# Attention layers of a graph network: the targets' terms summed by TensorE in 8 columns instead of by VectorE from 24

## Chip, cores and metric

One core of a Trainium2 chip runs the whole program in one launch. The metric is the device time of that launch in microseconds. Before the change it is 19,590.88 us, the median of three runs (19,589.14 to 19,596.62).

## The reference

The program is a stack of graph layers on 12,500 nodes and 212,500 edges: a graph convolution, a hyperbolic layer, three attention layers and two relational layers. The change is in the attention layers:

```python
def gat_layer(x, src, dst, W, a_src, a_dst, b):
    h = (x @ W).reshape(N, H, C)                 # H = 8 heads of C = 8
    alpha_s = jnp.einsum('nhc,hc->nh', h, a_src)
    alpha_d = jnp.einsum('nhc,hc->nh', h, a_dst)
    e = jax.nn.leaky_relu(alpha_s[src] + alpha_d[dst], NEG_SLOPE)
    m = jax.ops.segment_max(e, dst, num_segments=N)
    ex = jnp.exp(e - m[dst])
    denom = jax.ops.segment_sum(ex, dst, num_segments=N)
    alpha = ex / (denom[dst] + 1e-16)
    out = jax.ops.segment_sum(h[src] * alpha[:, :, None], dst, num_segments=N)
    return out.reshape(N, H * C) + b
```

The part at hand is `alpha_d[dst]`, eight numbers for each edge, and its sum with `alpha_s[src]`.

## The kernel before

Edges are sorted by target and padded to 1,664 columns of 128. A chunk is K = 8 such columns, 1,024 edges, and a layer has 208 chunks. `edges_attention` (L1662) handles them in one loop. Each engine has a list of steps with a lead: in turn t a step with lead n works on chunk t + n. `rounds` (L128) writes four turns into one loop body and jumps back behind it. Between engines there are only semaphores; on an engine the order is that of its list.

GpSimd gathers the source rows (`alpha_s` and h) of an edge by indirect DMA (L1724). ScalarE casts indices, computes the 0/1 member tiles (L1753, L1761) and exponentials (L1766). SyncE loads masks and positions.

TensorE's list is at L1941, and a turn has, in this order:

- `turn_logits`, lead 2 (L1917): 8 transposes of the logits, 128x8 to 8x128, into `ps_log`; waits for the leaky logits.
- `read_dst`, lead 3 (L1908): `alpha_d[dst]`. Since edges are sorted, the targets of a column of 128 edges lie in two neighbouring blocks of nodes (w = 0, 1), whose number is in a register. The 0/1 tile `memberT` is the stationary operand. The table `gat_here` holds each float32 as three bf16 parts (n = 0, 1, 2) of 8 heads, and all 24 columns are moved at once; the two blocks are accumulated in PSUM. This makes 8 x 2 = 16 matmuls of 24 columns.
- `product(0)`, lead 1 (L1939): messages by member tile, for columns 0 to 3 of a chunk. It is float32 and is recorded as 8 matmuls.
- `turn_maxima`, lead 2 (L1926, L1929): turns the maxima back; waits for VectorE's `shift_down` (L1856).
- `product(1)`, lead 1 (L1939): columns 4 to 7.

VectorE's list is at L1889. It has the eight additions `add(0)` to `add(7)` (L1884) of a chunk's products to a window of the sums in SBUF; each waits for the one before, and `add(0)` and `add(4)` wait for product(0) and product(1). Other steps are put between them: `of_targets` (L1807) adds the three parts, a reduction of 128x192 to 128x64 from PSUM; `logits` (L1813) adds `alpha_s`; `leaky_logits` (L1819); `arguments` (L1803); `tops_of` (L1797); `messages` (L1824); the two scans for running maxima (L1834, L1845); `shift_by` (L1851), `shift_down` (L1856), `rescale` (L1865) and `turned_ones` (L1789, L1791), which makes `memberT`. The semaphore `step_a` counts the steps from the reduction to the leaky logits.

The hyperbolic stage ahead of these layers has a lookup of the same kind (L1503), with three matmuls, one for each bf16 part, on one stationary tile:

```python
own = g.here[:, ds(regs[k], 1), :, :].rearrange("p o a d -> p (o a) d")
for n in range(3):
    last = nc.tensor.matmul(ps_src[:, k, :], memberT[:, q % 2, k, :], own[:, n, :],
                            start=n == 0, stop=n == 2)
```

Of the kernel before, what the change touches and what calls it, by code (L numbers as in the profile page):

```python
# [20 lines left out]
N, E, D = 12500, 212500, 64  # L21
H = 8
R = 65
RT = R + 2
K = 8
# [1636 lines left out]
def edges_attention(nc, g, name):  # L1662
# [4 lines left out]
    with Phase(nc, name) as ph:  # L1667
# [28 lines left out]
        dst_v = ps_dst[:, 0:3 * K * H].rearrange("p (k c) -> p k c", k=K)  # L1696
        top_v = ps_top[:, 0:K * H].rearrange("p (k h) -> p k h", k=K)
        log_flat = ps_log[0:H, :, :].rearrange("p k e -> p (k e)")
        with nc.Block() as block:
# [74 lines left out]
            def _(dve):  # L1774
# [30 lines left out]
                def of_targets(c, q, i):  # L1805
                    dve.wait_ge(dst_at, ready(c))
                    v.tensor_reduce(leaky[:, q % 2], dst_v.rearrange("p k (n h) -> p k h n", n=3), AX.X, ALU.add  # L1807
                                    ).then_inc(step_a, 1)

                def logits(c, q, i):  # L1810
                    dve.wait_ge(step_a, c * 2 + 1)
                    dve.wait_ge(got[q], 16 * K * (i + 1))
                    v.tensor_tensor(leaky[:, q % 2], leaky[:, q % 2], from_src[:, q, :, D:D + H], ALU.add  # L1813
                                    ).then_inc(step_a, 1)

                def leaky_logits(c, q, i):
                    one = leaky[:, q % 2].rearrange("p k h -> p (k h)")
                    dve.wait_ge(step_a, c * 2 + 2)
                    v.scalar_tensor_tensor(one, one, LRELU, one, ALU.mult, ALU.max).then_inc(logit, 1)  # L1819
# [69 lines left out]
                rounds(dve, [(windows, 0), (own_window, 1), (add(0), 0), (of_targets, 2), (add(1), 0), (logits, 2), (add(2), 0),  # L1889
# [5 lines left out]
            def _(pe):  # L1895
# [4 lines left out]
                def read_dst(c, q, i):  # L1900
                    regs = bases(nc, ENG.PE, g.base_tile, c, top=NB - 1)
                    pe.wait_ge(turned, ready(c))
                    pe.wait_ge(logit, free1(c))
                    alone(pe, mark_p)
                    for k in range(K):
                        own = g.gat_here[:, ds(regs[k], 2), :, :]
                        for w in range(2):
                            last = nc.tensor.matmul(dst_v[:, k, :], memberT[:, q % 2, w, k, :],  # L1908
                                                    own[:, w, :, :].rearrange("p n h -> p (n h)"),
                                                    start=w == 0, stop=w == 1)  # L1910
                    last.then_inc(dst_at, 1)
# [559 lines left out]
```

## Time and profile before

| | |
|---|---|
| Median of 3 runs | 19,590.88 us |
| Profiled execution: time / span | 19,596.62 / 19,594.9 us |
| PE (TensorE matmul) busy | 12,015.1 us (61%), 80,127 instructions |
| PEld (weight load) busy | 9,243.8 us (47%), 80,128 |
| DVE (VectorE) busy | 13,565.4 us (69%), 32,706 |
| ACT (ScalarE) busy | 5,957.2 us (30%) |
| POOL (GpSimd) busy | 11,354.9 us (58%) |
| Mean granted TensorE clock | 0.632 of full speed |

Times are microseconds unless marked ns. Busy shares are averages over stages of different make, so a single one says little on a stage. PE and PEld overlap: a matmul's weight load may run under the matmul ahead of it. Register, branch and semaphore instructions aren't counted as busy. In a row of the timeline come start, duration, engine, line, operation, output<-inputs and count; in brackets the idle time of the engine ahead of it and what ended it. A duration of several merged instructions is from the first start to the last end. Matmul ends are modelled.

### The profile page before, as it was taken

How to read it: one execution, taken by the hardware profiler on the slowest of the kernel's cores; microseconds unless marked ns; L12 is line 12 of the kernel's file. 1: busy time of each engine (PE TensorE's matmuls, PEld its weight loads, DVE VectorE, ACT ScalarE, POOL GpSimd, SP SyncE). 2: the span in 40 equal slices, each digit the busy share in tenths (PEclk: the TensorE clock that was granted, in tenths of full speed). 3: DMA queues.
4: the chain of work that ended last, by engine and by line, in shares of the span. 5: the costliest groups of instructions: out<-in, count | busy, mean ns of one | idle time of the engine just before them, and what ended most of it. 6: DMA issues, size and time to landing. Idle time of an engine off the chain costs nothing. (4 is left out here: it accounts for less than half of the span.)

```text
span 19594.9 us, 358855 instructions
## 1 busy us (share of the span) xinstructions
PE 12015.1 (61%) x80127; PEld 9243.8 (47%) x80128; DVE 13565.4 (69%) x32706; ACT 5957.2 (30%) x17808; POOL 11354.9 (58%) x11773
## 2 busy tenths in 40 slices
PE   3544338499995566665666656666587777763333
PEld 2322215366664455554555545555356666443332
DVE  4877769477776788887888878888655555543334
ACT  0111119155553233332333323333241111320000
POOL 0477750077774467773667637777207777147775
PEclk7555555577776566665666656666696666875555
DMA  5233334133344222222222222222492222751112
GB/s 187 65 94 94 94 81 123 46 103 103 103 103 71 59 53 54 54 53 46 53 53 53 53 45 54 53 53 54 124 372 54 52 53 53 279 206 26 26 26 46
DMA packets 1474195, 1652.50 MB, mean 84 GB/s; under 512 B 976448, under 2 KB 1080912, under 8 KB 1442002
## 3 DMA queue, kind: packets, MB, share of 16 engines
q1 hardware_dynamic: 1062709, 1057.28, 18.3%
q0 software_dynamic: 404480, 528.97, 14.1%
q10 hardware_dynamic: 6912, 65.18, 0.8%
q8 instruction: 37, 0.61, 0.0%
q14 instruction: 57, 0.46, 0.0%
HBM read 1028.20 MB, written 626.36 MB: 84 GB/s over the span
## 5 line engine op out<-in xcount | busy, mean ns | idle before, releaser
L1724 POOL DMA_INDIRECT gat_from_src<-gat_src_dram,gat_src_at x4992 | 4848.3, 971 | 2895.7 <-issue 1483.4
L2162 POOL DMA_INDIRECT rel_from_src<-typed_dram,rel_src_at x3328 | 3168.7, 952 | 2404.3 <-ACT rel_src_at L2176 1391.9
L1274 POOL DMA_INDIRECT all_node<-hyp_dst_dram,hyp_src_at x1768 | 1719.0, 972 | 1622.5 <-ACT hyp_src_at L1292 1091.9
L2292 PE MATMUL rel_ps_sum<-all_node,rel_msg 128*64 128x128 f32 x6656 | 1518.3, 404 | 1668.6 <-DVEq L2254 1639.6
L1939 PE MATMUL gat_ps_sum<-all_node,gat_msg 128*80 128x128 f32 x9984 | 2099.0, 378 | 44.6 <-DVE gat_msg L1824 6.1
L2292 PEld LDWEIGHTS rel_ps_sum<-all_node,rel_msg 128*64 128x64 f32 x6656 | 1214.1, 210 | 1920.5 <-DVEq L2254 1498.1
L1926 PE MATMUL gat_ps_top<-all_ident,gat_top 8*128 8x8 f32 x4992 | 616.6, 248 | 2365.0 <-DVE gat_sums L1865 2352.7
L1884 DVE TENSOR_TENSOR gat_sums<-gat_sums,gat_ps_sum 80x128 f32 x4992 | 1385.9, 278 | 832.4 <-issue 361.8
L776 POOL DMA_INDIRECT bucket_dram<-all_node,order_index x1664 | 1612.5, 969 | 531.4 <-issue 506.5
L1939 PEld LDWEIGHTS gat_ps_sum<-all_node,gat_msg 128*80 128x80 f32 x9984 | 1713.1, 218 | 112.6 <-issue 44.1
L1926 PEld LDWEIGHTS gat_ps_top<-all_ident,gat_top 8*128 8x128 f32 x4992 | 576.1, 214 | 2503.2 <-issue 2503.2
L1834 DVE TENSOR_TENSOR_SCAN gat_ps_log<-gat_masks,gat_carry,gat_ps_log 8x1024 f32<-8x1024 bf16 x624 | 1461.0, 2341 | 97.9 <-PE gat_ps_log L1917 95.6
L1753 ACT ACTIVATE gat_off<-all_iota,gat_edge 128x128 bf16<-128x128 bf16 x4992 | 1515.5, 386 | 0.0
L1845 DVE TENSOR_TENSOR_SCAN gat_top<-gat_masks,gat_ps_log 8x1024 f32<-8x1024 bf16 x624 | 1419.1, 2274 | 0.0
L2251 DVE TENSOR_TENSOR rel_sums<-rel_sums,rel_ps_sum 64x128 f32 x3328 | 919.4, 276 | 692.1 <-issue 510.6
L1917 PE MATMUL gat_ps_log<-all_ident,gat_leaky 128*8 128x128 f32 x4992 | 1163.8, 413 | 3.7 <-DVE gat_leaky L1819 3.7
L921 PE MATMUL order_ps_dst<-all_node 128*128 128x64 bf16 x4992 | 300.5, 240 | 1226.2 <-ACT all_node L801 1153.9
L2116 PE MATMUL typed_bank<-typed_w,typed_ft 64*128 64x512 f32 x3600 | 905.7, 586 | 106.3 <-ACT typed_res L2077 87.0
L1770 ACT ACTIVATE gat_shift<-gat_shift 8x1 f32<-8x1 f32 x624 | 126.2, 202 | 2467.6 <-DVE gat_shift L1856 2467.6
L921 PEld LDWEIGHTS order_ps_dst<-all_node 128*128 128x128 bf16 x4992 | 271.6, 129 | 1271.1 <-issue 922.9
L2043 DVE COPY typed_res<-typed_bank 128x512 f32<-128x512 f32 x800 | 516.8, 687 | 506.4 <-PE typed_bank L2116 444.8
L1917 PEld LDWEIGHTS gat_ps_log<-all_ident,gat_leaky 128*8 128x8 f32 x4992 | 622.3, 127 | 394.4 <-issue 44.8
(446 smaller groups left out, 26909.2 us busy)
## 6 DMA issues: line engine op xcount, KB each, us to landing
typed_dram<-typed_res SPq DMA_DIRECT2D x200, 2144.0 KB
gat_relrow<-in_rows_dram SPq DMA_DIRECT2D x624, 256.0 KB
all_node<-gcn_table_dram SPq DMA_DIRECT2D x1664, 48.0 KB
gat_from_src<-gat_src_dram,gat_src_at POOLq DMA_INDIRECT x4992
bucket_dram<-by_dst_zero ACTq DMA_DIRECT2D x48, 1326.0 KB
gsum_rec<-bucket_dram SPq DMA_DIRECT2D x221, 288.0 KB
all_node<-lo_rows_dram SPq DMA_DIRECT2D x221, 256.0 KB
rel_table<-inv_count_dram SPq DMA_DIRECT2D x1664, 32.5 KB
```

The lines of the kernel that those rows point to most:

```text
L776: nc.gpsimd.indirect_dma_start(g.bucket[:, :], bass.IndirectOffsetOnAxis(ap=index[:, q, k:k + 1], axis=0), rec[:, q, k, :], None).then_inc ...
L1274: nc.gpsimd.indirect_dma_start(from_dst[:, q, k, :], None, g.hyp_dst[:, :], bass.IndirectOffsetOnAxis(ap=src_at[:, q, k:k + 1], axis=0)).t ...
L1724: nc.gpsimd.indirect_dma_start(from_src[:, q, k, :], None, g.gat_src[:, :], bass.IndirectOffsetOnAxis(ap=src_at[:, q, k:k + 1], axis=0)).t ...
L1753: last = nc.scalar.activation(off[:, k, :], g.iota16[:, :], ACT.Abs, scale=-1.0, bias=edge[:, q, REL, k:k + 1])
L1834: v.tensor_tensor_scan(log_flat, masks[:, q, 0, :], log_flat, carry[:, 1 - s:2 - s], ALU.add, ALU.max).then_inc(step_b, 1)
L1845: v.tensor_tensor_scan(top[:, ::-1], masks[:, q, 1, ::-1], log_flat[:, ::-1], -BIG, ALU.add, ALU.max).then_inc(step_b, 1)
L1884: v.tensor_tensor(window, window, ps_sum[0:rows, k, :], ALU.add).then_inc(step_c, 1)
L1917: last = nc.tensor.transpose(ps_log[0:H, k, :], leaky[:, q % 2, k, :], g.ident[:, :])
L1926: nc.tensor.transpose(top_v[:, k, :], top[:, k * P:(k + 1) * P], g.ident[0:H, 0:H])
L1939: last = nc.tensor.matmul(ps_sum[0:rows, k, :], msg[:, q % 2, k, :], member[:, q, k, :], start=True, stop=True)
L2162: nc.gpsimd.indirect_dma_start(from_src[:, q, k, :], None, g.typed[:, :], bass.IndirectOffsetOnAxis(ap=src_at[:, q, k:k + 1], axis=0)).the ...
L2292: last = nc.tensor.matmul(ps_sum[0:D, k, :], msg[:, q % 2, k, :], member[:, q, k, :], start=True, stop=True)
```

## The change

The three parts get matmuls of their own that accumulate in the same 8 columns of PSUM, so that `alpha_d[dst]` comes out of TensorE summed. The step `of_targets` with its reduction and wait is gone, and `logits` reads PSUM. The accumulation is now over blocks and parts.

```diff
--- before.py
+++ after.py
@@ -1693,7 +1693,7 @@
         off = ph.sb("off", [P, K, P], BF16)
         ps_log, ps_sum = (ph.ps(n, [P, K, P]) for n in ("ps_log", "ps_sum"))
         ps_dst, ps_top = ph.ps("ps_dst", [P, 512]), ph.ps("ps_top", [P, 512])
-        dst_v = ps_dst[:, 0:3 * K * H].rearrange("p (k c) -> p k c", k=K)
+        dst_v = ps_dst[:, 0:K * H].rearrange("p (k h) -> p k h", k=K)
         top_v = ps_top[:, 0:K * H].rearrange("p (k h) -> p k h", k=K)
         log_flat = ps_log[0:H, :, :].rearrange("p k e -> p (k e)")
         with nc.Block() as block:
@@ -1802,20 +1802,14 @@
                     dve.wait_ge(expo, free1(c))
                     v.tensor_tensor(arg[:, :, :], leaky[:, q % 2], top_v, ALU.subtract).then_inc(back_u, 1)
 
-                def of_targets(c, q, i):
+                def logits(c, q, i):
                     dve.wait_ge(dst_at, ready(c))
-                    v.tensor_reduce(leaky[:, q % 2], dst_v.rearrange("p k (n h) -> p k h n", n=3), AX.X, ALU.add
-                                    ).then_inc(step_a, 1)
-
-                def logits(c, q, i):
-                    dve.wait_ge(step_a, c * 2 + 1)
                     dve.wait_ge(got[q], 16 * K * (i + 1))
-                    v.tensor_tensor(leaky[:, q % 2], leaky[:, q % 2], from_src[:, q, :, D:D + H], ALU.add
-                                    ).then_inc(step_a, 1)
+                    v.tensor_tensor(leaky[:, q % 2], dst_v, from_src[:, q, :, D:D + H], ALU.add).then_inc(step_a, 1)
 
                 def leaky_logits(c, q, i):
                     one = leaky[:, q % 2].rearrange("p k h -> p (k h)")
-                    dve.wait_ge(step_a, c * 2 + 2)
+                    dve.wait_ge(step_a, c + 1)
                     v.scalar_tensor_tensor(one, one, LRELU, one, ALU.mult, ALU.max).then_inc(logit, 1)
 
                 def messages(c, q, i):
@@ -1886,7 +1880,7 @@
                             dve.wait_ge(step_c, c * K + k + 1)
                             dve.sem_inc(added, 1)
                     return step
-                rounds(dve, [(windows, 0), (own_window, 1), (add(0), 0), (of_targets, 2), (add(1), 0), (logits, 2), (add(2), 0),
+                rounds(dve, [(windows, 0), (own_window, 1), (add(0), 0), (add(1), 0), (logits, 2), (add(2), 0),
                              (leaky_logits, 2), (arguments, 1), (add(3), 0), (add(4), 0), (add(5), 0), (tops_of, 1),
                              (messages, 1), (maxima_so_far, 2), (carry_on, 2), (maxima, 2), (add(6), 0), (shift_by, 2),
                              (add(7), 0), (shift_down, 2), (rescale, 1), (turned_ones, 4)])
@@ -1905,9 +1899,9 @@
                     for k in range(K):
                         own = g.gat_here[:, ds(regs[k], 2), :, :]
                         for w in range(2):
-                            last = nc.tensor.matmul(dst_v[:, k, :], memberT[:, q % 2, w, k, :],
-                                                    own[:, w, :, :].rearrange("p n h -> p (n h)"),
-                                                    start=w == 0, stop=w == 1)
+                            for n in range(3):
+                                last = nc.tensor.matmul(dst_v[:, k, :], memberT[:, q % 2, w, k, :], own[:, w, n, :],
+                                                        start=w + n == 0, stop=w + n == 3)
                     last.then_inc(dst_at, 1)
 
                 def turn_logits(c, q, i):
```

Since the file is six lines shorter there, later lines move: `read_dst` is L1903, the additions L1878, the leaky logits L1813, product L1933, turn_maxima L1920 and turn_logits L1911 in the new one.

How TensorE's instructions stand in the loop body, first of the present kernel (from the transposes to the next turn_maxima; `gat_ps_log`, `gat_ps_dst`, `gat_ps_sum` and `gat_ps_top` are PSUM tiles, `again_gat_here` is the table; ISA is an instruction that computes an address from a register):

```order
L1917 MATMUL gat_ps_log<-all_ident,gat_leaky 8x128 x8
L148 ISA
L148 TENSOR_LOAD again_base_tile
L1902 REGISTER_ALU
L1908 ISA
L1908 MATMUL gat_ps_dst<-again_gat_here,gat_memberT 128x24
...
L1936 REGISTER_ALU
L1937 ISA
L1939 MATMUL gat_ps_sum<-all_node,gat_msg 80x128 x4
L1926 MATMUL gat_ps_top<-all_ident,gat_top 128x8 x8
```

The pair of ISA and MATMUL stands 16 times there. Then the same place of the changed kernel:

```order
L1911 MATMUL gat_ps_log<-all_ident,gat_leaky 8x128 x8
L148 ISA
L148 TENSOR_LOAD again_base_tile
L1896 REGISTER_ALU
L1903 ISA
L1903 MATMUL gat_ps_dst<-again_gat_here,gat_memberT 128x8
...
L1930 REGISTER_ALU
L1931 ISA
L1933 MATMUL gat_ps_sum<-all_node,gat_msg 80x128 x4
L1920 MATMUL gat_ps_top<-all_ident,gat_top 128x8 x8
```

Here the pair stands 48 times. Nothing else moved on TensorE; the loop body of four turns has 425 rows where it had 169. The hyperbolic stage's loop body has 395 in both.

VectorE at the head of a turn, before (`gat_sums` is the sum in SBUF, `gat_leaky` the logits):

```order
L1884 ISA
L1884 TENSOR_TENSOR gat_sums<-gat_sums,gat_ps_sum 80x128
L1806 REGISTER_ALU
L1807 TENSOR_REDUCE gat_leaky<-gat_ps_dst 128x64
L1880 REGISTER_ALU
L1884 ISA
L1884 TENSOR_TENSOR gat_sums<-gat_sums,gat_ps_sum 80x128
L1811 ISA
L1812 ISA
L1813 TENSOR_TENSOR gat_leaky<-gat_leaky,gat_from_src 128x64
```

and in the changed kernel:

```order
L1878 ISA
L1878 TENSOR_TENSOR gat_sums<-gat_sums,gat_ps_sum 80x128
L1874 REGISTER_ALU
L1878 ISA
L1878 TENSOR_TENSOR gat_sums<-gat_sums,gat_ps_sum 80x128
L1806 REGISTER_ALU
L1807 ISA
L1808 TENSOR_TENSOR gat_leaky<-gat_ps_dst,gat_from_src 128x64
```

The reduction is gone, additions 0 and 1 now stand next to each other, and the sum of the logits still stands behind addition 1.

## Rows read from the trace of the kernel before

**Rows 1.** The page, 40 slices: TensorE busy in tenths, granted clock in tenths.
```profile
PE   3544338499995566665666656666587777763333
...
PEclk7555555577776566665666656666696666875555
```

**Rows 2.** Waits, 7000 to 8000 us: waiter, releaser, total us, times, longest.
```profile
PE gat_ps_top L1926 <- DVE gat_sums L1865: 339.1, 90, 4.4
...
DVE gat_sums L1884 <- PE gat_ps_sum L1939: 40.0, 68, 0.7
...
DVE gat_ps_log L1834 <- PE gat_ps_log L1917: 11.4, 54, 0.3
```

**Rows 3.** Timeline, first turn of a loop body, and the turn_maxima at either end.
```profile
7504.13 0.99 PE L1926 MATMUL gat_ps_top<-all_ident,gat_top 8*128 8x8 f32 x8 [4.23 <-DVE gat_sums L1865]
...
7505.80 0.28 DVE L1884 TENSOR_TENSOR gat_sums<-gat_sums,gat_ps_sum 80x128 f32 x1 [1.08 <-issue]
...
7506.89 0.21 DVE L1819 SCALAR_TENSOR_TENSOR gat_leaky<-gat_leaky 128x64 f32<-128x64 f32 x1
...
7508.45 1.96 PEld L1908 LDWEIGHTS gat_ps_dst<-again_gat_here,gat_memberT 128*128 128x128 bf16 x16
...
7510.65 1.10 PE L1939 MATMUL gat_ps_sum<-all_node,gat_msg 128*80 128x128 f32 x8
...
7515.23 0.99 PE L1926 MATMUL gat_ps_top<-all_ident,gat_top 8*128 8x8 f32 x8 [3.49 <-DVE gat_sums L1865]
```

**Rows 4.** Timeline, the second turn.
```profile
7516.36 0.28 DVE L1884 TENSOR_TENSOR gat_sums<-gat_sums,gat_ps_sum 80x128 f32 x1 [0.46 <-issue]
...
7516.41 2.00 PE L1939 MATMUL gat_ps_sum<-all_node,gat_msg 128*80 128x128 f32 x8
...
7516.83 0.27 DVE L1884 TENSOR_TENSOR gat_sums<-gat_sums,gat_ps_sum 80x128 f32 x1
...
7518.20 1.92 PE L1917 MATMUL gat_ps_log<-all_ident,gat_leaky 128*8 128x128 f32 x8
...
7518.54 0.70 DVE L1884 TENSOR_TENSOR gat_sums<-gat_sums,gat_ps_sum 80x128 f32 x2 [0.49 <-PE gat_ps_sum L1939]
...
7519.70 1.19 PEld L1908 LDWEIGHTS gat_ps_dst<-again_gat_here,gat_memberT 128*128 128x128 bf16 x16
...
7520.15 2.34 DVE L1834 TENSOR_TENSOR_SCAN gat_ps_log<-gat_masks,gat_carry,gat_ps_log 8x1024 f32<-8x1024 bf16 x1 [0.18 <-PE gat_ps_log L1917]
```

**Rows 5.** Timeline, into the third turn, and addition 0 behind the jump.
```profile
7525.71 0.14 DVE L1856 TENSOR_SCALAR gat_shift<-gat_shift 8x1 f32<-8x1 f32 x1 [0.23 <-DVE gat_sums L1884]
...
7526.34 0.48 DVE L1791 TENSOR_SCALAR gat_memberT<-gat_relrow,gat_lane 128x1024 bf16<-128x1024 bf16 x1
...
7527.28 0.28 DVE L1884 TENSOR_TENSOR gat_sums<-gat_sums,gat_ps_sum 80x128 f32 x1 [0.46 <-issue]
...
7528.38 0.21 DVE L1819 SCALAR_TENSOR_TENSOR gat_leaky<-gat_leaky 128x64 f32<-128x64 f32 x1
...
7531.94 1.16 PE L1939 MATMUL gat_ps_sum<-all_node,gat_msg 128*80 128x128 f32 x8
...
7549.98 0.28 DVE L1884 TENSOR_TENSOR gat_sums<-gat_sums,gat_ps_sum 80x128 f32 x1 [1.07 <-issue]
```

**Rows 6.** Groups by line: reads of 128x64 or 128x192 on VectorE.
```profile
L1807 DVE TENSOR_REDUCE gat_leaky<-gat_ps_dst 128x64 f32<-128x192 f32 x624 | 215.6, 346 | 5.1 <-PE gat_ps_dst L1908 5.1
...
L1813 DVE TENSOR_TENSOR gat_leaky<-gat_leaky,gat_from_src 128x64 f32<-128x64 f32 x624 | 136.6, 219 | 0.2
...
L1797 DVE TENSOR_TENSOR gat_msg<-gat_ps_top,gat_edge 128x64 f32<-128x64 f32 x624 | 132.9, 213 | 0.0
```

**Rows 7.** Timeline, hyperbolic stage, weight loads of L1503.
```profile
4997.78 3.06 PEld L1503 LDWEIGHTS hyp_ps_src<-by_src_here,hyp_memberT 128*128 128x128 bf16 x24
```

**Rows 8.** Windows: PE, PEld, DVE, ACT, POOL busy us (count), granted clock, DMA share, GB/s.
```profile
7504.00:7508.00 4.00, 3.87 (x22) 3.30 (x23) 2.58 (x11) 0.64 (x3) 3.06 (x4) 0.50 0.44 101
7508.00:7512.00 4.00, 3.61 (x30) 2.68 (x27) 3.83 (x7) 3.33 (x10) 2.47 (x3) 0.97 0.18 27
```

## The prediction

> **What bounds the kernel now.** I read the page's forty slices first [rows 1]: TensorE is 50 to 70% busy in the stretch of the three attention layers, and its granted clock stands near 0.6, so mostly at the lower of its two levels (1.2 GHz; 1.0 in a row is 2.4). Only these layers are touched. Each runs 208 turns, one a chunk. So what matters is which loop of waits sets the length of a turn, and how far the edit is from it.
>
> The waits of one millisecond in the middle (90 turns) [rows 2] show that VectorE waits for TensorE twice a turn: 68 times ahead of addition 4 (for the matmuls of L1939) and 54 times ahead of the first scan (for the transposes of L1917), 51.4 us together or 0.57 a turn. TensorE waits 90 times, 3.8 us each, for the vector work that ends in L1856 before it starts turn_maxima (L1926). So neither engine is the bound alone; a loop through both is. The timeline shows it [rows 3, 4]: L1926 starts at 7504.13 and again at 7515.23. From L1926 (15.23) by way of product(1) (16.41) and the transposes (18.20) to the scan (20.15) is 4.92; from the scan to the end of L1856 (25.85) is 5.70 [rows 5]; the rest, some 0.4, is the hop back to TensorE. That is 11.0 us, the present length of a turn. The clearest figure for the whole is addition 0 of every fourth turn: 7505.80 and 7549.98 [rows 3, 5], so 44.18 us for four turns, 11.045 each.
>
> In this loop read_dst (L1908) does not occur. It runs behind the transposes, followed by product(0) and by the pause of 3.8 us that I called TensorE's wait. That pause is the cover for whatever the edit adds.
>
> **The vector side of the change.** Each of 624 turns loses one reduction of 346 ns [rows 6]. It stands between additions 0 and 1, and addition 1 must wait for addition 0's result anyway. With the reduction between them they start 0.47 apart (16.36, 16.83); additions 4 and 5, with nothing between, take 0.70 together, of which each is 0.28, so they start 0.42 apart [rows 4]. The reduction is thus worth 0.05 us a turn on VectorE's own clockwork, 0.35 at the very most (the addition not waiting at all). In the loop above it does not stand, and VectorE waits for TensorE right behind it, ahead of addition 4. So of the two bounds, 0 and 0.35 x 624 = 218 us, I take 0.05, and only where the path passes it. The added logits read PSUM where they read SBUF; the factor for the tops, which reads 128x64 from PSUM, takes 213 ns and the present logits from SBUF 219 [rows 6], so I cost that at nothing.
>
> **The tensor side.** A turn had 16 matmuls in read_dst, each behind one address instruction (the rows called ISA); now it has 48 of each. The question is the pace. In the hyperbolic stage the kernel has exactly this form, three matmuls in a row on one stationary tile, each with its address instruction: 24 weight loads in 3.06 us [rows 7], one per matmul though the tile is the same, (3.06 - 0.10) / 23 = 0.128 us each. They move 128 columns. The present read_dst moves 24 and takes 1.96 us for 16 [rows 3], (1.96 - 0.10) / 15 = 0.124, at the full clock (granted 0.97 in that stretch [rows 8]). So neither columns nor clock set the pace; the issue of three instructions does, and 8 columns won't be quicker. 32 more groups are 32 x 0.128 = 4.10 us a turn. Bounds: 0 (all behind the array's other work) and 4.10 us.
>
> The Trainium skill ("TensorE: Matmul & The Clock Gate", Back-to-back issue gap) has matmuls of 1 to 64 columns some 25 ns apart when the clock is high. By that, 32 more would be an estimated 0.8 us, wholly inside the pause, and the kernel would not get slower. The rows of the same form in this trace stand at 0.128 and the rule is for matmuls without an address instruction between them, so I give it a small chance.
>
> **What is late next.** 4.10 exceeds the pause of 3.8, and it also pushes product(0), on which the next turn's addition 0 waits. When issue of read_dst can start is set by the leaky logits, whose result the transposes ahead of it wait for: their end to the start of product(0) is 7507.10 to 7510.65 (3.55) and 7528.59 to 7531.94 (3.35) [rows 3, 5]. That the array is still busy with transposes doesn't matter: in the second turn the loads of L1908 come in 1.19 us for 16 [rows 4], since they had been issued ahead. So the new loop spans two turns:
> addition 0 to end of leaky logits: 1.30 and 1.31, less 0.05 each: 2.51 for two passes;
> leaky logits to product(0): 3.55 + 3.35 = 6.90, plus 2 x 4.10 = 8.20;
> product(0) to turn_maxima behind it on the array, at 1.2 GHz as product(1) to the transposes, 16.41 to 18.20: 1.79, twice 3.58;
> turn_maxima to scan: 4.92, twice 9.84;
> scan to end of L1856: 5.70, twice 11.40;
> to the end of L1791 (25.85 to 26.82): 0.97, twice 1.94;
> to addition 0: 0.46, and 1.07 in the turn behind the loop's jump back [rows 5]: 1.53.
> Sum for two passes, which are four turns: 45.90 us, 11.48 a turn. The present loop stays 44.18. The one-turn loop through read_dst alone (1.25 + 3.4 + 4.1 + 2.13, where 2.13 is product to addition, 16.41 to 18.54) is 10.9 and doesn't bind. Difference 45.90 - 44.18 = 1.72 for four turns. A layer has 52 such fours, three layers 156; the last three turns of each layer have no read_dst, so 153: 153 x 1.72 = 263 us. In each layer the very first read_dst is waited for with nothing behind it: 3 x 4.1 = 12 us. Together +275 us. The profiled execution has 19,594.9 us of span and 19,596.6 of time, so 19,872 for its like; it lay 5.7 above the median, which gives 19,866.
>
> Here the clock decides. product(0) took 1.10 us at 2.4 GHz in the first turn [rows 3]; I set it at 1.2. Why: the clock is high in the stretch behind product(1) and the transposes, where two long runs stand back to back (0.50 in 7504 to 7508, 0.97 in 7508 to 7512 [rows 8]), and product(0) comes there because read_dst is short. With read_dst at 6 us, product(0) lies some 5 us behind that run, and I expect the high stretch to be over.
>
> **The rivals.** (a) product(0) keeps the high clock. Then 1.79 becomes about 0.9, twice, and the two-turn loop is 44.1: the present loop binds again, only the 12 us of the starts are left: 19,603. For it: it holds the high clock there in the first turn now. Against: the gap grows from 2 to 6 us. Partly true, it pulls the forecast down in proportion.
> (b) Faster: TensorE's pause goes away, and its clock stays high through product(0), product(1) and the transposes. Then product(0) to turn_maxima is 0.9; product(1) takes 1.10 and addition 4 comes 0.13 behind it, so 1.18 + 1.23 from turn_maxima, and 1.43 more to the scan (18.54 to 20.15 less the wait of 0.18): 3.84 for 4.92. The loop is 45.90 - 1.78 - 2.16 = 41.96 for four turns, -2.22 x 153 + 12 = -328: 19,263. It decides from 0.43 us saved in each turn (1.72 / 4), which is what a fast product(0) alone gives; VectorE alone would need 44.18 less four times its 0.57 of waits and 0.05, 41.7, and doesn't forbid it. For it: the hyperbolic stage, with TensorE at 90%, has 0.7 in the slices [rows 1]. Against: there too it isn't 1.0, and product(1) is slow in the present turns whatever stood before it. The Trainium skill (same page, The HAM clock gate) says that the low clock is the idle state and that a busy engine is let out of it; by that rule this rival's time holds.
> (c) The added groups are nearly free (their pace that of the array, 16 in 1.19 us or less): 32 of them fit in the pause, time unchanged or up to 0.05 x 624 = 31 us less: 19,575 to 19,591.
> (d) The issue can't run ahead of the array: transposes end (4.92 behind turn_maxima), then 48 x 0.128 + 0.24 and product(0) 1.79: 13.1 a turn, +2.05 x 624 = 1280: 20,870. Against: the 1.19 row above.
> (e) TensorE's loop body grows from 169 to 425 rows in the written order (the largest present one, of the hyperbolic stage, has 395), and the jump back costs more. On VectorE a jump shows as 0.6 us (1.07 against 0.46). If TensorE had to wait 1 to 3 us per jump, 156 of them add 150 to 450: 20,020 to 20,320.
>
> **How the numbers follow.** Forecast 0.72 (its own range 19,790 to 19,930), (a) 0.08, (b) 0.05, (c) 0.05, (d) 0.03, (e) 0.07. The range takes the forecast, a product(0) that is fast in up to three quarters of the turns, and a cheap form of (e): 19,650 to 19,990. What can be told from no change is 0.2%, 39 us. Faster: (b) and a sliver of (c), 0.06. Within: (a) and (c), 0.11. Slower: the rest, 0.83.
>
> **What would show it.** L1903 (read_dst in the new file) with 29,952 matmuls and as many loads, 0.128 us apart, some 6 us a run. Addition 0 every fourth turn 45.9 us apart. TensorE's wait ahead of turn_maxima nearly gone, VectorE's wait ahead of addition 4 grown from 0.4 to over 1 us. product(0) at 1.8 to 2.0 us. The forecast falls if product(0) stays at 1.1 us, if four turns take 44.2 or less, or if the groups stand closer than 0.1 us.

## The result

The changed kernel takes 19,892.93 us (median of 4 runs, 19,887.24 to 19,895.66) against 19,593.75 us for the kernel before in the same session (19,589.14 to 19,601.04). The ratio is 1.0152, interval 1.0135 to 1.017: slower by 299 us. Forecast were +275 us and 19,866 us, in a range of 19,650 to 19,990.

The page of the changed kernel: TensorE's busy time, its forty slices, the granted clock in the slices, and the queue that fetches instructions.

```profile
PE 14629.5 (74%) x100095; PEld 11369.9 (57%) x100096; DVE 13457.3 (68%) x32082; ACT 5956.9 (30%) x17808; POOL 11319.2 (57%) x11773
...
PE   3443337599994999997999979999687777763333
...
PEclk7555555577776555555555555555596666875555
...
q8 instruction: 46, 0.75, 0.0%
```

In the attention layers TensorE went from mostly 5 or 6 tenths to 9, and the digit of the granted clock from 6 to 5 (both [rows 1] before). Between 7000 and 8000 us the granted clock was 0.65 and is 0.58, not far above the lower level of 0.50. So the engine is busy nearly all the time, and its clock is lower than before.

Waits of the changed kernel, 7000 to 8000 us: waiter, releaser, total us, times, longest.

```profile
DVE gat_sums L1878 <- PE gat_ps_sum L1933: 104.0, 112, 1.5
...
PEld gat_ps_top L1920 <- issue: 32.8, 87, 0.6
...
DVE gat_ps_log L1828 <- PE gat_ps_log L1911: 11.5, 55, 0.3
```

TensorE's own wait for VectorE ahead of turn_maxima, 339.1 us in [rows 2], is not in the list any more; ahead of the weight loads of turn_maxima 32.8 us are left of 359.0. VectorE's wait for the products went from 40.0 to 104.0 us. The wait ahead of the scan stayed.

The timeline of four turns, cut to the steps of the forecast's sum (start, duration, engine, line):

```profile
7504.77 0.71 DVE L1878 TENSOR_TENSOR gat_sums<-gat_sums,gat_ps_sum 80x128 f32 x2 [1.07 <-issue]
...
7505.82 0.21 DVE L1813 SCALAR_TENSOR_TENSOR gat_leaky<-gat_leaky 128x64 f32<-128x64 f32 x1
...
7507.61 5.80 PEld L1903 LDWEIGHTS gat_ps_dst<-again_gat_here,gat_memberT 128*128 128x128 bf16 x48
...
7513.64 1.99 PE L1933 MATMUL gat_ps_sum<-all_node,gat_msg 128*80 128x128 f32 x8
...
7515.56 1.02 PE L1920 MATMUL gat_ps_top<-all_ident,gat_top 8*128 8x8 f32 x8
...
7520.51 2.34 DVE L1828 TENSOR_TENSOR_SCAN gat_ps_log<-gat_masks,gat_carry,gat_ps_log 8x1024 f32<-8x1024 bf16 x1 [0.18 <-PE gat_ps_log L1911]
...
7526.06 0.14 DVE L1850 TENSOR_SCALAR gat_shift<-gat_shift 8x1 f32<-8x1 f32 x1 [0.23 <-DVE gat_sums L1878]
...
7526.69 0.48 DVE L1791 TENSOR_SCALAR gat_memberT<-gat_relrow,gat_lane 128x1024 bf16<-128x1024 bf16 x1
...
7527.62 0.70 DVE L1878 TENSOR_TENSOR gat_sums<-gat_sums,gat_ps_sum 80x128 f32 x2 [0.45 <-issue]
...
7528.66 0.21 DVE L1813 SCALAR_TENSOR_TENSOR gat_leaky<-gat_leaky 128x64 f32<-128x64 f32 x1
...
7536.28 1.99 PE L1933 MATMUL gat_ps_sum<-all_node,gat_msg 128*80 128x128 f32 x8
...
7538.20 1.02 PE L1920 MATMUL gat_ps_top<-all_ident,gat_top 8*128 8x8 f32 x8
...
7542.99 2.34 DVE L1828 TENSOR_TENSOR_SCAN gat_ps_log<-gat_masks,gat_carry,gat_ps_log 8x1024 f32<-8x1024 bf16 x1
...
7550.73 0.71 DVE L1878 TENSOR_TENSOR gat_sums<-gat_sums,gat_ps_sum 80x128 f32 x2 [1.06 <-issue]
```

Read as the two-turn loop: addition 0 at 7504.77, leaky logits done at 7506.03, product(0) at 7513.64 (7.61 later; 3.55 in [rows 3]), turn_maxima at 15.56, scan at 20.51, L1850 done at 26.20, L1791 done at 27.17, addition 0 at 27.62. And once more: leaky logits done 28.87, product(0) 36.28, turn_maxima 38.20, scan 42.99. Addition 0 behind the jump is at 7550.73, 45.96 us after the first; in [rows 3, 5] it was 44.18.

That is one stretch. From addition 0 of chunk 8 to that of chunk 200 in each layer, four turns take 46.083 us on average in the trace of the change and 44.238 before, 1.845 more. 153 times that is 282 us, and with the 12 us at the starts of the layers below it is 294 of the 299 us. So the loss lies in the length of the turn.

The first read_dst of a layer, with nothing beside it, and the vector instruction that waits for it (its wait in brackets); then that vector instruction in the trace of the kernel before:

```profile
6557.98 6.19 PEld L1903 LDWEIGHTS gat_ps_dst<-again_gat_here,gat_memberT 128*128 128x128 bf16 x48 [23.15 <-issue]
...
6564.29 0.22 DVE L1808 TENSOR_TENSOR gat_leaky<-gat_ps_dst,gat_from_src 128x64 f32<-128x64 f32 x1 [5.82 <-PE gat_ps_dst L1903]
```

```profile
6560.80 0.36 DVE L1807 TENSOR_REDUCE gat_leaky<-gat_ps_dst 128x64 f32<-128x192 f32 x1 [1.73 <-PE gat_ps_dst L1908]
```

48 loads in 6.19 us, (6.19 - 0.10) / 47 = 0.130 each; the wait is 5.82 us where it was 1.73.

### The profile page after: what moved, and what is told of

Its sections match the earlier page's. It is cut to its first block and busy times, and to the rows that moved or that the text cites. A ratio compares the mean times of both kernels' runs of the same rounds, so it can differ in the third digit from the quotient of the medians.

```text
span 19893.2 us, 417676 instructions
## 1 busy us (share of the span) xinstructions
PE 14629.5 (74%) x100095; PEld 11369.9 (57%) x100096; DVE 13457.3 (68%) x32082; ACT 5956.9 (30%) x17808; POOL 11319.2 (57%) x11773
## 5 line engine op out<-in xcount | busy, mean ns | idle before, releaser
L1903 PE MATMUL gat_ps_dst<-again_gat_here,gat_memberT 128*128 x29952 | 3011.5, 179 | 69.3 <-DVE gat_memberT L1791 68.1
L1903 PEld LDWEIGHTS gat_ps_dst<-again_gat_here,gat_memberT 128*128 128x128 bf16 x29952 | 2481.2, 103 | 705.1 <-issue 70.1
L1933 PE MATMUL gat_ps_sum<-all_node,gat_msg 128*80 128x128 f32 x9984 | 2484.8, 431 | 47.9 <-DVE gat_msg L1818 5.7
L1878 DVE TENSOR_TENSOR gat_sums<-gat_sums,gat_ps_sum 80x128 f32 x4992 | 1393.8, 279 | 1227.8 <-PE gat_ps_sum L1933 746.2
L1933 PEld LDWEIGHTS gat_ps_sum<-all_node,gat_msg 128*80 128x80 f32 x9984 | 2022.6, 251 | 110.1 <-issue 25.6
L1911 PE MATMUL gat_ps_log<-all_ident,gat_leaky 128*8 128x128 f32 x4992 | 1156.3, 411 | 1.7 <-DVE gat_leaky L1813 1.7
L1911 PEld LDWEIGHTS gat_ps_log<-all_ident,gat_leaky 128*8 128x8 f32 x4992 | 635.0, 128 | 371.7 <-issue 17.8
```

The source lines that it names most:

```text
L1878: v.tensor_tensor(window, window, ps_sum[0:rows, k, :], ALU.add).then_inc(step_c, 1)
L1911: last = nc.tensor.transpose(ps_log[0:H, k, :], leaky[:, q % 2, k, :], g.ident[:, :])
L1933: last = nc.tensor.matmul(ps_sum[0:rows, k, :], msg[:, q % 2, k, :], member[:, q, k, :], start=True, stop=True)
```

## The experiments

The length of a turn is taken from GpSimd's gathers, eight in each turn: their count between 7000 and 8000 us, so 8000 / count. It is good to some 0.02 us. The table has every run; ratios are against the kernel before on the same chip.

| run | median us | ratio (95% interval) | gathers in 1 ms | us a turn |
|---|---|---|---|---|
| before | 19,594 | | 726 | 11.02 |
| the change | 19,893 | 1.0152 (1.0135 to 1.017) | 695 | 11.51 |
| e1, tensor side alone | 19,948 | 1.0169 (1.0152 to 1.0186) | 693 | 11.54 |
| e2, vector side alone | 19,602 | 0.9993 (0.9984 to 1.0003) | 725 | 11.03 |
| e3, blocks at fixed places | 19,610 | 0.9998 (0.9989 to 1.0008) | 725 | 11.03 |
| e5, read_dst cut in two | 19,629 | 1.0009 (0.9999 to 1.0018) | 726 | 11.02 |
| e6, two parts of three | 19,586 | 0.9996 (0.9986 to 1.0006) | 726 | 11.02 |
| e7, 64 matmuls, 48 addresses | 19,905 | 1.0159 (1.0142 to 1.0176) | 694 | 11.53 |
| e8, 64 matmuls, 64 addresses | 20,798 | 1.0612 (1.0595 to 1.063) | 619 | 12.92 |
| f8, before with 8 filler matmuls | 19,358 | 0.9878 (0.9862 to 0.9895) | 751 | 10.65 |
| f16, before with 16 | 19,609 | 1.0009 (1.0 to 1.0019) | 723 | 11.07 |
| g1, f8 with the vector side | 19,354 | 0.9876 (0.986 to 0.9893) | 751 | 10.65 |

### The two sides of the change, each alone

e1 keeps the reduction and issues the 48 matmuls, each part into its own 8 of the 24 columns:

```diff
-                            last = nc.tensor.matmul(dst_v[:, k, :], memberT[:, q % 2, w, k, :],
-                                                    own[:, w, :, :].rearrange("p n h -> p (n h)"),
-                                                    start=w == 0, stop=w == 1)
+                            for n in range(3):
+                                last = nc.tensor.matmul(dst_v[:, k, n * H:(n + 1) * H], memberT[:, q % 2, w, k, :],
+                                                        own[:, w, n, :], start=w + n == 0, stop=w + n == 3)
```

> The kernel before with 48 matmuls of 8 columns in read_dst, each into its own 8 of the 24 columns, and the reduction on VectorE kept. Theory (two-turn loop through read_dst and product(0), the reduction worth 0.05 us a turn): as the changed kernel plus 2 x 0.05 per four turns, 15 us, so 19,905 to 19,915 us, four turns 46.2 us. Rival (the reduction counts with its full 346 ns, and the matmuls cost accordingly more): 216 us more than the changed kernel, 20,110. Rival (accumulating six matmuls into the same 8 columns is what costs): near the kernel before.

e2 is the changed kernel with one part of three:

```diff
-                            for n in range(3):
-                                last = nc.tensor.matmul(dst_v[:, k, :], memberT[:, q % 2, w, k, :], own[:, w, n, :],
-                                                        start=w + n == 0, stop=w + n == 3)
+                            last = nc.tensor.matmul(dst_v[:, k, :], memberT[:, q % 2, w, k, :], own[:, w, 0, :],
+                                                    start=w == 0, stop=w == 1)
```

> The changed kernel with only the first of the three bf16 parts read, so 16 matmuls of 8 columns, and no reduction; the targets' terms lack their two lower parts. Theory: the loop from turn_maxima through transposes and scans, in which the reduction isn't, sets the turn, so 19,560 to 19,600 us, within 0.2% of the kernel before; groups in read_dst still 0.128 us apart although they move 8 columns instead of 24. Rival (the reduction counts in full): 19,378.

One millisecond of e1, then of e2: PE, PEld, DVE, ACT, POOL busy us (count), granted clock, DMA share, GB/s.

```profile
7000.00:8000.00 1000.00, 991.46 (x7119) 815.27 (x7117) 808.15 (x1903) 362.26 (x1127) 668.23 (x693) 0.58 0.22 51
```

```profile
7000.00:8000.00 1000.00, 661.33 (x4538) 547.95 (x4536) 827.93 (x1907) 379.97 (x1183) 701.91 (x725) 0.59 0.23 54
```

The whole loss is on the tensor side: 1.0169 against 1.0152. The chip of e1 was a slower one (its kernel before took 19,616 us), so its 19,948 us is read against that: +332 us, 33 more than the change. 15 were expected, and the two intervals overlap widely; the 216 us of the rival are excluded. The traces are finer: measured as above, four turns take 46.175 us in e1 where the change has 46.083. The reduction thus costs 0.09 us in the two passes of the two-turn loop, where 0.10 was expected; over 153 that is 14 us. Alone, the vector side brings nothing that can be measured: 14 us less, interval -31 to +6. 725 against 726 gathers says the same. Its first read_dst of a layer, 16 matmuls of 8 columns, takes 2.09 us for the weight loads, as the kernel before with its 24 columns does: the number of columns doesn't set the pace, as expected.

### What in a group sets the pace

e3 takes the register out of the address, so its matmuls read other blocks than those of the edges' targets:

```diff
-                        own = g.gat_here[:, ds(regs[k], 2), :, :]
+                        own = g.gat_here[:, k:k + 2, :, :]
```

> The changed kernel with the table's blocks at fixed places instead of those in registers, so the 48 matmuls of read_dst have no address instruction; the values read are not those of the edges' targets. Theory (issue of address instruction, weight load and matmul sets the 0.128 us): groups stand 0.03 to 0.085 us apart, read_dst shrinks from 6.2 to 4 us or less, product(0) comes 2 us earlier, the loop of the kernel before binds again: 19,580 to 19,620 us. Rival (the weight load of 128 columns sets it, some 0.1 us each): spacing 0.10 to 0.11. Rival (something else on TensorE, as the accumulation): spacing stays 0.128, 19,893.

The timeline of e3, the 48 loads of read_dst and the product(0) behind them, then the loads of the first read_dst of a layer:

```profile
7506.37 1.59 PEld L1903 LDWEIGHTS gat_ps_dst<-again_gat_here,gat_memberT 128*128 128x128 bf16 x48
...
7507.91 1.97 PE L1933 MATMUL gat_ps_sum<-all_node,gat_msg 128*80 128x128 f32 x8
```

```profile
6548.00 1.36 PEld L1903 LDWEIGHTS gat_ps_dst<-again_gat_here,gat_memberT 128*128 128x128 bf16 x48 [22.99 <-issue]
```

All 48 loads come in 1.59 us, product(0) directly behind, and the time is that of the kernel before. They stand (1.59 - 0.10) / 47 = 0.032 apart, and 0.027 in the first read_dst of a layer, which has nothing ahead of it on the array; in the same place the change has 0.130. That is at the low end of the expected 0.03 to 0.085 and far below the 0.10 of the rival with the weight load. So a weight load of 128 columns for each matmul is not what costs; without the address instructions there is no loss.

e6 takes 16 groups away again, e7 and e8 add 16 matmuls. In e7 the added one reads what the first of three reads, in e8 four of its heads:

```diff
# e6
-                            for n in range(3):
+                            for n in range(2):
                                 last = nc.tensor.matmul(dst_v[:, k, :], memberT[:, q % 2, w, k, :], own[:, w, n, :],
-                                                        start=w + n == 0, stop=w + n == 3)
+                                                        start=w + n == 0, stop=w + n == 2)
# e7, behind the three
+                            nc.tensor.matmul(spare[:, 0:H], memberT[:, q % 2, w, k, :], own[:, w, 0, :], start=True, stop=True)
# e8, in its place
+                            nc.tensor.matmul(spare[:, 0:H // 2], memberT[:, q % 2, w, k, :], own[:, w, 0, H // 2:H], start=True, stop=True)
```

> The changed kernel with two of the three bf16 parts read: 32 groups in read_dst instead of 48; the targets' terms lack the lowest part. Theory (two loops, the longer binds): the two-turn loop is 46.1 - 2 x 16 x 0.128 = 42.0 us for four turns, below the 44.1 of the loop without read_dst, so nothing is left of the loss: 19,580 to 19,620 us. Rival (each added group costs the same, 299 us for 32): 16 more than before cost half, 19,740 to 19,760.

> The changed kernel with 16 more groups in read_dst, 64 in all, the added ones into a spare PSUM tile. Theory: 16 x 0.128 = 2.05 us more in each pass. The two-turn loop becomes 46.1 + 4.1 = 50.2 us for four turns; the one-turn loop (addition 0, leaky logits, read_dst, product(0), addition 0) becomes 4 x (1.25 + 1.11 + 8.42 + 2.13) = 51.6 and overtakes it: +7.5 x 153 = 1150 us, 20,700 to 20,800. Rival (same cost per group as from 16 to 48): 20,040. Rival (issue wholly in series with the rest, 16 x 0.128 x 624): 21,170.

> As the run with 64 matmuls, but the 16 added ones read another address (the upper four of the eight heads), so each has its own address instruction: 64 address instructions in read_dst; before, the 16 added matmuls shared the address of another one and had none, and the time stayed at 19,905 us. Theory now (the address instruction alone holds up TensorE's queue 0.128 us, loads and matmuls ride along): 16 x 0.128 = 2.05 us more a turn, the one-turn loop binds with 4 x (1.25 + 1.11 + 8.42 + 2.13) = 51.6 us for four turns: 20,700 to 20,800 us. Rival (a run of address instructions has a fixed cost and more of them are free as well): 19,905. Rival (two-turn loop only): 50.2 us, 20,520.

The instructions of read_dst by source line (count: min/median/max ns, first and last start), in e7 the three and then the added one:

```profile
L1904 PEldq FUSED_REGOPS  x29952: 46/46/52, 6558.3 to 14214.8; - x200
...
L1904 PEld LDWEIGHTS gat_ps_dst<-again_gat_here,gat_memberT x29952: 94/103/153, 6558.4 to 14214.9; 128*128 128x128 bf16 x200
...
L1906 PEld LDWEIGHTS gat_spare<-again_gat_here,gat_memberT x9984: 94/104/120, 6558.7 to 14214.9; 128*128 128x128 bf16 x200
```

and in e8 the added one:

```profile
L1906 PEldq FUSED_REGOPS  x9984: 46/46/46, 6559.2 to 15103.3; - x200
```

e7 came out otherwise than every theory on record had it: 16 more matmuls and 16 more loads in each turn cost nothing (1.0159 against 1.0152, 694 gathers against 695). The rows tell why: address instructions (FUSED_REGOPS) are 29,952 as in the change. The added matmul reads an address already computed and got none. e8 gives it one, and the time rises by 893 us.

The start of a layer shows the same with no loop around it. It is VectorE's wait for the first read_dst, here of e3, e6, e7 and e8:

```profile
6549.49 0.22 DVE L1808 TENSOR_TENSOR gat_leaky<-gat_ps_dst,gat_from_src 128x64 f32<-128x64 f32 x1 [0.81 <-PE gat_ps_dst L1903]
```

```profile
6557.26 0.22 DVE L1808 TENSOR_TENSOR gat_leaky<-gat_ps_dst,gat_from_src 128x64 f32<-128x64 f32 x1 [3.77 <-PE gat_ps_dst L1903]
```

```profile
6564.72 0.22 DVE L1809 TENSOR_TENSOR gat_leaky<-gat_ps_dst,gat_from_src 128x64 f32<-128x64 f32 x1 [5.82 <-PE gat_ps_dst L1904]
```

```profile
6567.15 0.23 DVE L1809 TENSOR_TENSOR gat_leaky<-gat_ps_dst,gat_from_src 128x64 f32<-128x64 f32 x1 [7.74 <-PE gat_ps_dst L1904]
```

| run | pairs of load and matmul | address instructions | VectorE's wait, us |
|---|---|---|---|
| e3 | 48 | 0 | 0.81 |
| before | 16 | 16 | 1.73 |
| e6 | 32 | 32 | 3.77 |
| the change | 48 | 48 | 5.82 |
| e7 | 64 | 48 | 5.82 |
| e8 | 64 | 64 | 7.74 |

Each 16 address instructions add 2.04 or 2.05 us, 0.128 each. In e8 15 of the 16 added ones stand ahead of the last matmul that VectorE waits for: 1.92 us, again 0.128 each. The cost thus comes with the address instruction, 0.128 us of TensorE's queue for each, and the load and the matmul behind it, or two of each, pass within that time. In all these runs a matmul that uses the address follows it; an address instruction without one was not run.

e6 and e8 also give the shape: 16 address instructions are free (before), 32 are free (e6), 48 cost 299 us, 64 cost 1,202 us. It is a maximum of loops, not a price per piece. e8's 12.92 us a turn is 51.7 for four, where the one-turn loop had 51.6.

### Is it the place or the amount?

e5 has the same instructions as the change, with the second half of read_dst behind product(0):

```diff
-                rounds(pe, [(turn_logits, 2), (read_dst, 3), (product(0), 1), (turn_maxima, 2), (product(1), 1)])
+                rounds(pe, [(turn_logits, 2), (read_first, 3), (product(0), 1), (read_second, 3), (turn_maxima, 2), (product(1), 1)])
```

read_first loads the registers and does columns 0 to 3 of a chunk, read_second columns 4 to 7 and signals `dst_at`.

> The changed kernel with read_dst cut in two: the groups of four edge columns stand before product(0), the other four behind it, ahead of turn_maxima. All instructions are the same. Theory: the array works off product(0) (1.9 us) while the second half is issued, so that time drops out of the two-turn loop, and addition 0 is not held up: per four turns 46.1 less 2 x 1.0 to 1.9, below the 44.2 of the old loop, so 19,590 to 19,680 us. Rival (the mere issue time of TensorE's queue in a turn is the bound, wherever it stands): 19,893.

The timeline of e5: first half, product(0), second half, turn_maxima.

```profile
7508.68 2.11 PEld L1911 LDWEIGHTS gat_ps_dst<-again_gat_here,gat_memberT 128*128 128x128 bf16 x24
...
7510.93 1.10 PE L1941 MATMUL gat_ps_sum<-all_node,gat_msg 128*80 128x128 f32 x8
...
7511.75 2.33 PEld L1911 LDWEIGHTS gat_ps_dst<-again_gat_here,gat_memberT 128*128 128x128 bf16 x24
...
7515.21 0.99 PE L1928 MATMUL gat_ps_top<-all_ident,gat_top 8*128 8x8 f32 x8 [1.05 <-DVE gat_sums L1859]
```

The 48 groups are all there (24 loads at 7508.68, 24 at 7511.75), and turn_maxima waits again for VectorE, 1.05 us. The loss is gone: 1.0009, 726 gathers.

product(0) takes 1.10 us in this turn where it takes 1.99 in the change, so the clock could be what helps. But it takes over 1.8 us in 46 of 90 turns of the millisecond, as in this one:

```profile
7544.54 1.99 PE L1941 MATMUL gat_ps_sum<-all_node,gat_msg 128*80 128x128 f32 x8
...
7548.16 0.99 PE L1928 MATMUL gat_ps_top<-all_ident,gat_top 8*128 8x8 f32 x8 [0.35 <-DVE gat_sums L1859]
```

In each of these turns too turn_maxima waits for VectorE, 0.27 us at the least and 0.90 on average (0.88 in the others), so TensorE is in time with either clock. TensorE's amount of work didn't set the turn; the order did, since product(0), on which both turn_maxima and the next addition 0 wait, stood behind 6.2 us of address instructions. It doesn't beat the kernel before: the loop of [rows 3, 4] binds again.

### The clock of the other loop

That loop has product(1) and the transposes in it. product(1) takes 2.00 us, at a granted clock of 0.50, which is 1.2 GHz, and the transposes 1.9 us in most turns. The fast rival, (b) of the prediction, rested on the higher clock for both. f8 is the kernel before with eight matmuls of 512 columns on constants behind product(0), result unused; f16 has sixteen.

```diff
+                def filler(c, q, i):
+                    for k in range(8):
+                        nc.tensor.matmul(ps_fill[:, :], g.ident16[:, :], repeat(g.iota16[:, :], 4), start=True, stop=True)
-                rounds(pe, [(turn_logits, 2), (read_dst, 3), (product(0), 1), (turn_maxima, 2), (product(1), 1)])
+                rounds(pe, [(turn_logits, 2), (read_dst, 3), (product(0), 1), (filler, 1), (turn_maxima, 2), (product(1), 1)])
```

> The kernel before with eight matmuls of 512 columns on constants into a spare PSUM tile, issued behind product(0), in the pause ahead of turn_maxima; their result is not used. They take 8 x 0.43 = 3.4 us at 1.2 GHz, 1.7 at 2.4; the pause is 3.3 to 3.8. Theory (product(1) and the transposes are on the loop and are slow because of the pause ahead of them): the granted clock of these layers rises from about 0.6 to 0.8 or more, product(1) takes 1.1 us in at least part of the turns, and four turns shorten by up to 2.2 us (VectorE alone would need about 42): 19,250 to 19,550 us. Rival (the clock stays as it is): the fill just reaches turn_maxima, no change to +100 us.

> The same with sixteen matmuls of 512 columns. At 2.4 GHz they take 3.4 us and fill the pause, at 1.2 GHz 6.8 and delay turn_maxima by 3.5 us. Theory: TensorE has hardly a gap left, the clock holds at 2.4 GHz in nearly all of the turn, four turns take 42 to 42.5 us: 19,250 to 19,330 us. Rival (the clock falls anyway in part of the turns): each such turn is up to 3.5 us longer, 19,700 to 20,900.

One turn of f8's timeline (L1927 turn_maxima, L1944 product(1), L1918 transposes, L1835 scan, L1935 the filler), then three of its waits:

```profile
7504.60 0.63 PE L1927 MATMUL gat_ps_top<-all_ident,gat_top 8*128 8x8 f32 x8 [0.29 <-DVE gat_sums L1866]
...
7505.29 1.10 PE L1944 MATMUL gat_ps_sum<-all_node,gat_msg 128*80 128x128 f32 x8
...
7506.98 1.04 PE L1918 MATMUL gat_ps_log<-all_ident,gat_leaky 128*8 128x128 f32 x8 [0.59 <-DVE gat_leaky L1820]
...
7508.95 2.34 DVE L1835 TENSOR_TENSOR_SCAN gat_ps_log<-gat_masks,gat_carry,gat_ps_log 8x1024 f32<-8x1024 bf16 x1
...
7511.35 3.40 PE L1935 MATMUL gat_ps_fill<-all_iota,all_ident 128*128 128x512 bf16 x8
...
7515.03 0.63 PE L1927 MATMUL gat_ps_top<-all_ident,gat_top 8*128 8x8 f32 x8 [0.28 <-DVE gat_sums L1866]
```

```profile
PE gat_ps_top L1927 <- DVE gat_sums L1866: 64.2, 79, 2.0
...
PE gat_ps_log L1918 <- DVE gat_leaky L1820: 59.8, 83, 1.3
...
DVE gat_sums L1885 <- PE gat_ps_sum L1944: 2.3, 5, 0.6
```

and one millisecond of the change, of f8 and of f16 (columns as above):

```profile
7000.00:8000.00 1000.00, 989.01 (x7123) 813.73 (x7122) 793.71 (x1822) 362.59 (x1129) 669.24 (x695) 0.58 0.25 51
```

```profile
7000.00:8000.00 1000.00, 862.84 (x5433) 575.49 (x5431) 866.91 (x2066) 390.43 (x1217) 740.59 (x751) 0.81 0.28 55
```

```profile
7000.00:8000.00 1000.00, 915.12 (x5945) 597.52 (x5944) 836.85 (x1985) 376.15 (x1171) 706.01 (x723) 0.85 0.27 53
```

product(1) takes 1.10 us where it took 2.00 [rows 4], VectorE's wait for it falls from 40.0 to 2.3 us, and TensorE now waits for the leaky logits ahead of the transposes. The granted clock is 0.81. f8 is 1.2% faster than the kernel before and beats both. f16 has a still higher clock, 0.85, and gains nothing over the kernel before. Its waits:

```profile
PE gat_ps_top L1927 <- DVE gat_sums L1866: 33.8, 45, 0.8
...
DVE gat_arg L1804 <- PE gat_ps_top L1930: 21.3, 22, 1.0
```

In 90 turns TensorE waits for VectorE ahead of turn_maxima only 45 times (33.8 us, at most 0.8), where f8 has 79 waits and 64.2 us in its 94. The filler of two turns shows why:

```profile
7507.66 5.42 PE L1935 MATMUL gat_ps_fill<-all_iota,all_ident 128*128 128x512 bf16 x16
...
7517.96 3.62 PE L1935 MATMUL gat_ps_fill<-all_iota,all_ident 128*128 128x512 bf16 x16
```

The second runs at a granted clock of 1.00 and turn_maxima still waits for VectorE behind it; during the first the clock is 0.66. In the half of the turns in which the filler takes 4.6 to 5.4 us, turn_maxima has nothing to wait for but the filler, and 22 times VectorE then waits for the result. So the longer filler holds turn_maxima up there, which eats what the clock gives elsewhere. The expectation of 19,250 to 19,330 fails. The rival (the clock falls in part of the turns) had the mechanism; its price of 19,700 or more was too high, at 19,609.

g1 is f8 with the vector side of the change (as e2):

> The kernel before with the eight filler matmuls of 512 columns, and with the vector side of the change: no reduction, and only the first of the three bf16 parts read by 16 matmuls of 8 columns (the targets' terms lack their lower parts). With the filler alone 19,358 us, 42.67 us for four turns, and VectorE now nearly sets the turn. Theory (the reduction is worth 0.05 us a turn on VectorE, since addition 1 waits for addition 0 anyway): 0.2 us per four turns, 31 us, 19,320 to 19,345 us. Rival (with VectorE as the bound it counts with its 0.35 us): 19,140. Rival (nothing): 19,358.

19,354 us, ratio 0.9876 against 0.9878, both with intervals of some 33 us to either side: nothing like the 218 us of a reduction that counts in full, and the expected 31 us don't show either. The granted clock of g1 is 0.79 where f8 has 0.81, and VectorE waits 7.7 us for the products in the millisecond where it waited 2.3; whether that is all that takes the reduction's place stays open.

## Why the prediction came out, and the step that missed

**The loop that binds before** (turn_maxima, product(1), transposes, scan, back): e2, e3, e5 and e6, which relieve read_dst in four ways, all return to 11.02 to 11.03 us a turn and not below. Right. One name was incomplete: TensorE's wait ahead of turn_maxima ends with L1865, as [rows 2] has it, and not with L1856. turn_maxima also waits for `rescale`, which ends 0.13 us behind L1856 and so lies within the 0.4 us that the prediction calls the hop back. The sum doesn't change.

**The vector side, nothing to 0.05 us.** e2 shows nothing on its own, g1 nothing with a faster TensorE. Where the path passes the reduction, the size comes out: addition 0 to the end of the leaky logits is 1.26 and 1.25 us here, 1.30 and 1.31 before, and e1 differs from the change by 0.09 us in two passes. In g1 the expected 0.05 a turn did not show.

**The tensor side, 4.10 us.** The start of a layer measures it directly: VectorE's wait for the first read_dst is 5.82 us where it was 1.73, so 4.09 more. Leaky logits to product(0) are 7.61 in the first turn, forecast 3.55 + 4.10 = 7.65. The Trainium skill ("TensorE: Matmul & The Clock Gate", Back-to-back issue gap) has 25 ns between small matmuls at the high clock. e3, without address instructions, comes near it, 0.027 to 0.032 us at a granted 0.50; the change with its 0.130 does not. **Here one step was wrong in its reason:** I put the 0.128 us down to "the issue of three instructions". e7 and e8 show that it goes with the address instruction, and that a further load and matmul are free beside it. The sum wasn't touched, since each matmul had one, but e7's expectation of 20,700 to 20,800 us failed for it, at 19,905. That the total came out in spite of this reason is owed to the form of the row that the price was read from, which is that of the change.

**The two-turn loop, 45.90.** Measured 45.96 in this stretch and 46.08 on average. Its terms: product(0) to turn_maxima 1.92 (7513.64 to 15.56, and 36.28 to 38.20) where I had 1.79 from product(1) to the transposes, 0.13 short each time, 0.26 for four turns. turn_maxima to scan 4.95 and 4.79 where I had 4.92 twice; the second is shorter as the clock rose within the transposes. With 0.04 less in each pass from the leaky logits to product(0), the errors nearly cancel in this stretch, which is luck. For the whole, the median gives +299 where 275 were forecast, and the interval (265 to 333 us) holds both. The one term that was mis-sized beyond reading error is that 1.79: it is worth 153 x 0.26 = 40 us. Of the 0.26 us the average four turns keep 0.18 (46.08 against 45.90).

**product(0) at the lower clock.** 1.99 us in both turns of the rows, and 1.96 to 1.99 in all 618 turns in which it follows a read_dst. Right; rival (a) fell.

**Rivals.** (b) did not come in the change, though TensorE is busy to 989 of 1000 us, but a faster product(1) and faster transposes do pay: in f8 the kernel before, with a filler, runs at 0.81 and saves 233 us. The changed kernel at such a clock was not run. The Trainium skill (same page, The HAM clock gate) calls the low clock the idle state; the change's row, 989 of 1000 us busy at a granted 0.58, doesn't fit that reading, f8's 0.81 does, and the measured rows decide: a busy share near one didn't bring this kernel the high clock. (c) failed on the spacing of 0.130. (d) failed: product(0) comes 7.61 us behind the leaky logits, as the sum had it, and the loads start at 7507.61 while the transposes are under way; a turn is 11.5 us and not 13.1. (e): the instruction queue has 46 packets of 16 KB for 37, 9 more in all and not for each jump, and addition 0 behind the jump waits 1.06 us where it waited 1.07. On TensorE the transposes behind the jump start at 7506.16, 0.13 us after the leaky logits are done. No cost of the larger body shows. (d), (e) and the forecast itself have a chance of 0.82 together, and (a) and (c) without its sliver 0.12: the prediction's 0.83 and 0.11 are each off by 0.01.

## What to carry to other kernels

Moving a sum from VectorE to TensorE "for free" costs address instructions if the operand's place is in a register: in a run of small matmuls like this one count those, not the matmuls, and read the pace from a stage that already has the form. Before crediting a saved instruction, ask whether its engine is waiting right behind it; before debiting an added one, add up the loop that it joins, with the wait that covers it. The order on the engine can undo the whole loss: what others wait for goes ahead of the long run of small instructions.

## What the runs showed of the hardware

- An address instruction with the load and matmul behind it (FUSED_REGOPS, 46 ns in the rows) takes 0.128 to 0.130 us of TensorE's queue, with 8 moving columns as with 128, and 0.124 with 24 at a granted 0.97; 16 matmuls with weight loads and no address instruction of their own beside 48 with one cost nothing (e7), 16 more address instructions 893 us over 624 turns (e8), 1.4 us a turn.
- 48 pairs of a 128x128 load and a matmul of 8 columns without address instructions took 1.36 us in e3 at a granted 0.50, with nothing ahead of them on the array, where the change took 6.19.
- TensorE at 989 of 1000 us busy was granted 0.58 in the change; with 863 of 1000 in f8 it was granted 0.81. In these rows the recorded busy share doesn't tell the clock.
- Eight unused matmuls in a pause were worth 233 us (1.2%): product(1) behind the pause took 1.10 us where it took 2.00. Sixteen were worth nothing: in half of the turns they took 4.6 to 5.4 us, more than the pause.
